# Reordering the adapters of a per-batch linear layer: ranked by batches, the least used one last

**Profile.** The page is one execution under the profiler, slowest core; times in us unless marked ns, Lnnn a source line. Parts: engine busy times, 40 slices in busy tenths (PEclk is TensorE's granted clock), DMA queues, the critical chain, the costliest instruction groups (busy, mean ns, idle before and its releaser), DMA issues.

```text
span 1090.7 us, 21572 instructions
## 1 busy us (share of the span) xinstructions
PE 1070.3 (98%) x5844; PEld 916.1 (84%) x5845; DVE 672.6 (62%) x1236; ACT 500.6 (46%) x1021; POOL 218.5 (20%) x354
## 2 busy tenths in 40 slices
PE   7999999999998999999999999999999999999997
PEld 7999888888887888888888888888887888888887
DVE  5878833745738457573555597755555467566766
ACT  1122123835728447563556562155555344343544
POOL 2211010200202011110111000165553322222220
PEclk9999999999999999999999999999999999999999
DMA  9688593673947649583676362289999999999995
GB/s 309 236 334 314 218 331 108 232 271 111 358 155 240 245 144 333 189 267 114 232 252 219 109 147 96 82 309 364 361 365 350 347 402 349 337 358 351 326 336 200
DMA packets 126125, 283.57 MB, mean 260 GB/s; under 512 B 28146, under 2 KB 35570, under 8 KB 124146
## 3 DMA queue, kind: packets, MB, share of 16 engines
q1 hardware_dynamic: 96592, 180.59, 47.0%
q0 software_dynamic: 29216, 102.25, 26.3%
q10 hardware_dynamic: 258, 0.01, 0.0%
HBM read 181.50 MB, written 101.29 MB: 259 GB/s over the span
## 4 chain that ended last, share of the span: by engine, by line
PE 82%; DMA 8%; DVE 3%; SPq 3%; issue 2%; ACT 1%; POOL 0%; ACTq 0%; DVEq 0%; POOLq 0%
PE psum L1576 18%; PE psum L1578 18%; PE psum L1577 18%; PE psum L1587 5%; PE psum L1704 4%; PE psum L1828 3%; PE psum L1829 3%; PE psum L1696 3%; PE psum L1722 2%; PE psum L1724 2%; PE psum L1837 2%; PE psum L1705 1%; DMA out<-x1t 1%; DMA xp<-act_scratch 1%; SPq L550 1%
## 5 line engine op out<-in xcount | busy, mean ns | idle before, releaser
L1576 PE MATMUL psum<-base_hi,xp_hi 128*128 128x512 f32 (+3 forms) x520 | 202.8, 390 | 0.0
L1577 PE MATMUL psum<-base_lo,xp_hi 128*128 128x512 f32 (+3 forms) x520 | 198.4, 381 | 0.0
L1578 PE MATMUL psum<-base_hi,xp_lo 128*128 128x512 f32 (+3 forms) x520 | 198.3, 381 | 0.0
L1576 PE MATMUL psum<-w,xp_hi 128*128 128x512 f32 x448 | 181.2, 404 | 0.0
L1578 PE MATMUL psum<-w,xp_lo 128*128 128x512 f32 x448 | 176.8, 395 | 0.0
L1577 PE MATMUL psum<-w,xp_hi 128*128 128x512 f32 x448 | 176.6, 394 | 0.0
L701 POOL DMA_DIRECT2D raw<-w1T x112 | 59.2, 528 | 412.6 <-DVE w L1146 391.3
L1146 DVE TENSOR_TENSOR w<-raw,w 128x1024 fp32r<-128x1024 f32 x112 | 132.0, 1221 | 11.3 <-issue 5.3
L879 ACT ACTIVATE xp_hi<-xp 128x256 fp32r<-128x256 f32 x124 | 51.1, 416 | 159.5 <-PE psum L1578 148.0
L1578 PEld LDWEIGHTS psum<-base_hi,xp_lo 128*128 128x128 f32 x520 | 97.8, 188 | 18.2
L1577 PEld LDWEIGHTS psum<-base_lo,xp_hi 128*128 128x128 f32 x520 | 97.9, 188 | 17.3
(11 more groups left out here) (295 smaller groups left out, 1953.5 us busy)
## 6 DMA issues: line engine op xcount, KB each, us to landing
raw<-w1T POOLq DMA_DIRECT2D x120, 512.0 KB, 6.7
delta_scratch<-dl SPq DMA_DIRECT2D x80, 512.0 KB, 4.3
xp<-act_scratch SPq DMA_DIRECT2D x74, 256.0 KB, 3.2
act_scratch<-yT SPq DMA_DIRECT2D x72, 256.0 KB, 2.5
act_scratch<-x1g SPq DMA_DIRECT2D x16, 1024.0 KB, 5.1
x1t<-act_scratch SPq DMA_DIRECT2D x64, 256.0 KB, 4.8
out<-x1t SPq DMA_DIRECT2D x62, 256.0 KB, 5.4
xg<-xT SPq DMA_DIRECT2D x15, 1024.0 KB, 9.0
```

What stands on the lines that cost most here:

```text
L1576: mm(out, a_hi, b_hi, start=start, stop=False, skip_group_check=True)
L1577: mm(out, a_hi, b_lo, start=False, stop=False, skip_group_check=True)
L1578: return mm(out, a_lo, b_hi, start=False, stop=stop, skip_group_check=True)
```

**Starting point.**

| what | value |
|---|---|
| time, median of 3 runs | 1094.9 us (1094.36 to 1095.61) |
| the profiled execution's own time | 1092.63 us |
| span of its profile | 1090.7 us |
| TensorE (PE) busy | 1070.3 us, 98% |
| VectorE (DVE) busy | 672.6 us, 62% |
| ScalarE (ACT) busy | 500.6 us, 46% |
| mean granted TensorE clock | 0.997 |

**Computes.**

```python
def _L1_cond_ref(x, weight, adapter_ids):
    w = weight[adapter_ids]                       # (64, 1024, 1024) out of 16 adapters
    return jnp.einsum('bij,bkj->bik', x, w)

x = x + _L0_ffn_ref(_L0_cond_ref(x, itok_B_0_15, L0_cond_weights), ...)
x = x + _L1_ffn_ref(_L1_cond_ref(x, L1_cond_weight, itok_B_1_14), L1_ffn_base_w, L1_ffn_base_b,
                    L1_ffn_A, L1_ffn_B, L1_ffn_router_w)
```

**Modification.** The rank is taken from the number of batches (`nseq`) instead of the number of pairs (`np`). Before, rank 0 (the most pairs) got position 0, the last rank position 1, rank 1 position 2 and so on inwards, so that the middle ranks came last. Now the adapter of the last rank, the one with the fewest batches, goes to the last position, and the others alternate as before between many and few. The number of small VectorE operations in `index_2` goes up by one.

```diff
--- before.py
+++ after.py
@@ -373,6 +373,7 @@
         nsw_f = idx[0:NW, 640:704]
         home_hot_f = idx[0:NB, 288:352]
         total_f = idx[0:1, 112:113]
+        least_f = idx[0:NW, 114:115]
         later_f = idx[0:NB, 113:114]
         last_f = idx[0:1, 448:448 + NW + 1]
         iota_i = idx[:, 1152:1280].bitcast(I32)
@@ -382,7 +383,7 @@
         hotT_f = idx[0:NW, 1024:1088]
         npw_f = idx[0:NW, 1088:1152]
         prefix_ps = bank(6)[0:NB, 0:16]
-        npb_ps = bank(6)[0:NB, 16:32]
+        nsb_ps = bank(6)[0:NB, 16:32]
         npc_ps = bank(6)[0:NW, 32:33]
         nseq_ps = bank(6)[0:NW, 33:34]
         pos_ps = bank(6)[0:NB, 34:35]
@@ -998,19 +999,21 @@
                 link(ts(nsw_f, ones_f[0:NW, :], nseq_f, None, ALU.mult))
                 link(dve.scalar_tensor_tensor(out=odd_f, in0=np_f, scalar=2.0, in1=nseq_ps,
                                               op0=ALU.mult, op1=ALU.subtract))
-                link(ts(cmp_f, npb_ps[0:NW, :], 0.0, None, ALU.is_gt))
+                link(ts(cmp_f, nsb_ps[0:NW, :], 0.0, None, ALU.is_gt))
                 link(dve.reduce_sum(count_f, cmp_f, AX.X))
                 link(ts(used_f, np_f, 0.0, None, ALU.is_gt))
-                link(ts(cmp_f, npb_ps[0:NW, :], np_f, None, ALU.is_gt))
-                link(ts(eq_f, npb_ps[0:NW, :], np_f, None, ALU.is_equal))
+                link(ts(cmp_f, nsb_ps[0:NW, :], nseq_f, None, ALU.is_gt))
+                link(ts(eq_f, nsb_ps[0:NW, :], nseq_f, None, ALU.is_equal))
                 link(ts(tmp_f[0:NW, 0:NW], iota_f[0:NW, 0:NW], part_f[0:NW, :], None, ALU.is_lt))
                 link(tt(eq_f, eq_f, tmp_f[0:NW, 0:NW], ALU.mult))
                 link(tt(cmp_f, cmp_f, eq_f, ALU.add))
                 link(dve.reduce_sum(rank_f, cmp_f, AX.X))
                 link(tt(pos_f, count_f, rank_f, ALU.subtract))
-                link(ts(pos_f, pos_f, 2.0, -1.0, ALU.mult, ALU.add))
-                link(ts(rank_f, rank_f, 2.0, None, ALU.mult))
-                link(tt(pos_f, pos_f, rank_f, ALU.min))
+                link(ts(least_f, pos_f, 1.0, None, ALU.is_equal))
+                link(ts(pos_f, pos_f, 2.0, -3.0, ALU.mult, ALU.add))
+                link(dve.scalar_tensor_tensor(out=pos_f, in0=rank_f, scalar=2.0, in1=pos_f, op0=ALU.mult, op1=ALU.min))
+                link(dve.scalar_tensor_tensor(out=pos_f, in0=least_f, scalar=count_f, in1=pos_f,
+                                              op0=ALU.mult, op1=ALU.add))
                 link(ts(r_f, iota_f[0:NW, 0:NW + 1], pos_f, None, ALU.is_equal))
                 link(ts(r_f, r_f, used_f, None, ALU.mult))
                 link(ts(npw_f, ones_f[0:NW, :], np_f, None, ALU.mult))
@@ -1552,7 +1555,7 @@
                 if n == 1:
                     last = mm(prefix_ps, before_f, hot_f, start=True, stop=True)
                 elif n == 2:
-                    mm(npb_ps, ones_f, hot_even_f, start=True, stop=True)
+                    mm(nsb_ps, ones_f, hot_f, start=True, stop=True)
                     mm(npc_ps, hot_f, even_f, start=True, stop=True)
                     last = mm(nseq_ps, hot_f, ones_f[:, 0:1], start=True, stop=True)
                 elif n == 3:
```

**Estimate beforehand.** TensorE was taken to bound the adapter stage. The 5.2 us lost at the lone pair, less 0.3 us of waiting and 0.1 us for an added VectorE operation, gave 1094.9 - 4.8 = 1090.1 us, between 1088.2 and 1092.6.

**Outcome.** Change in run time: -0.37%.

The changed kernel takes 1089.45 us (median, 1088.85 to 1090.22) where the kernel before took 1094.63 us beside it; the medians are 5.2 us apart. The recorded ratio is 0.9963, which is 4.1 us, with a 95% interval from 0.9948 to 0.9978, or 2.4 to 5.7 us less. Single executions of the kernel before spread over several us (1092.23 to 1096.37 here), so the size is known less well than the direction.

What follows compares the result with a forecast made beforehand.

Steps and rivals of the forecast that it cites:

- the split is too much for the lone pair: Sixth adapter's only pair: 9.8 us of VectorE subtractions beside its other work don't fit into 10.13 us; 5.2 us are lost.
- 0.3 us of waiting: Sixth place of the adapter stage: an adapter with 2 batches there costs at most 0.3 us of waiting, taken off the gain.
- The step that failed: Behind the adapter stage: what follows starts earlier by the whole 4.8 us, as its chain begins at TensorE.
- The danger that was named: Last lone pair leaves 3.7 us less for loading experts' matrices, new token order disturbs later stages; costing 7 us gives 1097.
- The forecast of 4.8 us: Whole kernel: 5.2 us lost in the lone pair, less 0.3 us waiting and 0.1 us for the added VectorE operation.

**Why the prediction was right, but for one step.**

**The main cause.** The gain comes from one lone pair, a pair that holds one batch instead of two. The adapter with one batch had the sixth place, and in its only pair (10.13 us of TensorE when nothing waits) the whole next matrix had to be split into its two parts by ScalarE and VectorE. TensorE waited, then ran slow, and 5.2 us were lost. Each pair opens with a turn, in which TensorE transposes the product of the pair before: from the turn at 315.70 us to that at 368.74 there were 53.04 us, where the same steps without a wait take 47.88. In the last place nothing is split in this pair. The adapter stage went from 473.49 to 468.66 us, 4.83 us less. With only this adapter moved, in the old ranking, the stage took 468.81 us; with only the ranking by batches, and this adapter in the second place, it took 474.05 us and the time was that of before (ratio 1.0012, 0.9990 to 1.0033).

**That the split is too much for the lone pair.** This was read from one row, eight subtractions of 1.221 us on VectorE, and from the wait of 2.1 us for VectorE. It held: with only half of each matrix split, in the old order, the 53.04 us became 48.94. The size of the loss was taken from the turns, not from the wait: besides the 2.1 us there was a wait of 1.0 us, which the prediction did not name. Both stand in the first of these stretches of the kernel before (each row: stretch, its length, then busy us of PE, PEld, DVE, ACT and POOL with counts, granted clock as a share, DMA share, GB/s):

```profile
340.00:354.00 14.00, 10.88 (x60) 8.84 (x58) 10.94 (x15) 12.76 (x19) 3.01 (x7) 1.00 0.98 333
354.00:357.50 3.50, 3.50 (x10) 2.48 (x11) 3.50 (x6) 3.33 (x6) 1.49 (x3) 0.58 0.95 334
```

TensorE stood idle for 14.00 - 10.88 = 3.1 us (2.1 and 1.0 us in the list of waits) while ScalarE was busy for 12.76 us of 14; then its clock was granted at 0.58. At that clock 0.42 of 3.5 us, 1.5 us, are lost on top; the last 0.6 us or so were not assigned. VectorE alone is not shown to be the limit: ScalarE worked without a gap from 341.22 to 357.35 us and VectorE from 347.44 to 362.35 us, and the half split took work from both. The Trainium skill (VectorE: DVE Perf Modes, "Why `tensor_tensor` can't do 2×_2P or 4×") says that an operation on two tensors needs both read ports and so can't fetch two elements of one tensor at a time. The traces agree in so far as 1024 elements per partition took 1.22 us and 512 took 0.69 us: 0.53 us for 512 more, about one element in 1.0 ns.

**What the adapter in its place costs.** The forecast took off 0.3 us of waiting for the adapter with 2 batches that takes the sixth place. Its full pair did end with one wait of 0.3 us, but the two steps from its turn on took 0.26 and 0.20 us more than without a wait (13.16 for 12.90, 11.24 for 11.04), 0.46 us in all. The sum gives 5.2 - 0.3 = 4.9 us for the stage, which gained 4.83: the term was too small by 0.16 us, and small differences at other adapters made up for most of it.

**The step that failed.** The prediction held that the stages behind start earlier by the whole gain of the adapter stage. That is wrong. From the last turn of the adapter stage to the routing's first product on TensorE there were 33.44 us before and 35.64 after, and 35.28 when the changed kernel ran once more: about 2 us are given back. The danger that was named, less time for loading the experts' matrices, was not what did it: those loads landed in 6.0 us (median) against 5.9, and no split of ScalarE behind the last turn waited for one. What did it is a queue. SyncE issues four small stores of 0.5 us each and two loads ahead of the store of `yT` (a product of the stage, on its way to memory). It gets to that store only 0.5 us behind the last turn, where it was 5.9 us ahead. By the traces 3.10 us of these 6.35 are the shorter last pair (9.42 us between its turns for 12.52), and 3.25 us are the small stores, which start later behind the turn that opens this pair, as their data waits on VectorE for the end of a split; no run changed the store's place alone. ScalarE's next copy into `yT` waits 2.95 us for it, and the experts' splits stand behind that copy in program order. VectorE follows these splits, and its low parts of the base tiles, which TensorE needs, come late. With this copy put behind the first two splits of the experts the routing's sums came 33.41 us after the turn (the kernel took 1087.96 us beside 1094.28); the same move in the kernel before changed nothing (33.44 us), since there TensorE's own work fills this stretch (33.40 us busy of 33.40). Both together show that the order of ScalarE's instructions, not VectorE's amount of work, cost the 2 us.

**How much the time shows of this.** Net, the traces leave 2.63 us (2.87 when run once more). By the ratios the first comparison showed 4.1 us (2.4 to 5.7), the second 3.4 us (1.6 to 5.2); the medians were 5.2 and 2.8 us apart. The forecast of 4.8 us lies in both intervals, but by the traces it is too large by the give-back. That the median of 1089.45 us came so near to the forecast 1090.1 was in part luck, from the spread of single executions. The small VectorE operation that was added can't be told from the spread: the first turn came between 141.28 and 144.11 us in traces that share the start or differ from it by one or a few such operations.

**What to carry to other kernels.**

Where one engine's next operand is prepared during its last piece of work, compare the preparation with the shortest such piece, not with the mean: here 9.8 us of VectorE work against 10.13 us, beside its other duties. Put the short piece where nothing has to be prepared behind it. Then look at what the in-order queues (the DMA issues of one engine, a copy that waits for a store) had hidden behind the long piece that stood there: a shorter last step exposes it, and an instruction that waits for a store should not stand ahead of work that others need.

**What had not been expected of the hardware.**

TensorE's clock fell in the middle of a busy stage: after waits of 1.0 and 2.1 us, with 10.88 us of work in the 14 us before, the granted clock was 0.58 between 354.0 and 357.5 us, a mix of its two levels, 1.2 and 2.4 GHz. With the lone pair in the second place it was 0.66 from 218 to 223 us, behind waits of 1.0 and 2.3 us; with half the split and one wait of 0.9 us it stayed at 1.00. So 3.1 us of waiting went with a loss of 5.2. The Trainium skill (TensorE: Matmul & The Clock Gate, "What's actually happening") says that a gate sets the clock by how busy the engine has been lately; the rows agree with that.
